# A transformer layer with a permuting mixture of experts on 8 cores: x loaded later, expert results stored in 4 KB runs, a block's operands made on GpSimd, and the last scatter normalised and stored by ACT

## The chip, the cores and the metric
One Trainium2 chip, all 8 cores. Each core works on 4 of the 32 sequences with the same program; nothing passes between cores. The metric is the device time of the slowest core in microseconds (us). Cores 0 to 3 are one die, 4 to 7 the other.

## What is computed
For x of 32 x 2048 x 1024: causal attention with 8 query heads and one key/value head (dimension 128, a sinusoidal encoding added to q and k), projected by Wo, added to x and normalised. Then a mixture of experts in which each of 128 experts takes, from every group of 32 tokens, the one with the highest logit:

```python
x = _layernorm(x + attn(x) @ Wo)
grouped = x.reshape(b, s // 32, 32, d)
logits = einsum('bntd,des->bntes', grouped, Wc) + bc + tie
perm = (logits == max(logits, axis=-3))
permuted = einsum('bntd,bntes->bnesd', grouped, perm)
inner = relu(einsum('bnesd,esdf->bnesf', permuted, W1) + b1)
result = einsum('bnesd,bntes->bntd', einsum('bnesf,esdf->bnesd', inner, W2) + b2, perm)
y = _layernorm(x + result)
```

## The kernel before
**Tiles and stages.** A core has 16 blocks of 512 tokens (4 a sequence, `n`), taken in 4 batches of 4 (`BATCHES`, `s`). Per block: keys, values and queries from xT (unit_k, unit_v, unit_q, L414 to L465), attention (emit_scores L483, emit_pv L514), then `unit_wo` (L593): Wo, the addition of x in a tile `xw`, and the first layer norm. Its normalised rows go, as bf16, into `x2b` and, as f32, back into `xw`, from where POOL issues a store to DRAM (`x_scratch`, the spill, L623); when that has landed, `load_x` (L569) puts x of the next block into the same tile. `gate_half` (L642) computes logits and a one-hot matrix pmT, and its transpose; for the third block of a batch (`lb == 2`) that transpose waits in `pmc`.
For each batch, `e1_phase` (L716) runs by itself on PE: `gather` multiplies x2b by spread-out one-hot operands (`operand`, made by `spread_out`, L636, by multiplying with a mask), 512 columns at a time; ACT or DVE evacuate the result to `gq`; `expert` multiplies with the first expert weights `w1s`. At its end the bias (L787) and ReLU (L799 on ACT, L802 on DVE) write `inr`. The operands of the batch's third block are made at the start of e1_phase from pmc into the tiles `pr` (L728), by DVE.
`unit_e2` (L849) is the second expert product: 8 evacuations fill one 1 MB buffer `rpn` (a ring of two, three in the last batch), and `store` (L870) sends it to DRAM (`rp_scratch`) in two transfers on SP. `unit_scatter` (L913) takes them back: `load_rpe` (L891) loads 1 MB for each tile of 128 tokens, `load_x2f` (L897) the spilled rows, PE brings the results to their tokens, DVE adds and takes statistics (L930, L576, L580), POOL computes scale and offset (L581 to L587), normalises (L939) and issues the store of y (L943).

**What orders the work.** e2 and scatter of batch s run between the attention steps of the following blocks (`FFN_PLACES`, L1004); those of the last batch run at the end, with nothing beside them. Every engine's program is written out by a planner at build time: `Prog.put` (L57) keeps a clock for each engine and a date `P.when[token]` for each result, from given costs; `segment` (L1051) takes at each moment the piece whose inputs are dated earliest. A transfer that has to wait for something is put off: `when_reached` (L286) keeps it until PE's planned clock passes the date of what it waits for (`flush`, L289), and only then is it written into SP's or POOL's program. On the chip each engine goes through its program in order, so an instruction that waits holds up what is behind it, and SP issues all loads and the stores of rpn. At the end of each segment `flush(True)` writes out all that is pending.

Of the kernel before, what the change touches and what calls it, by code (L numbers as in the profile page):

```python
# [129 lines left out]
def build_nc():  # L130
# [462 lines left out]
    def unit_wo(n, t4, half):  # L593
        s, qb = divmod(n, NQB)
        b, ps = mbank()
        for h in range(H):
            t = P.pe(lambda e, h=h: e.matmul(  # L597
                ps, atT[:, h * 512 + t4 * 128: h * 512 + t4 * 128 + 128],
                w_o[:, h * 1024 + half * 512: h * 1024 + half * 512 + 512], start=(h == 0), stop=(h == H - 1)),
                wo_tok + [free[b], at_tok[(n, h)]] if h == 0 else [at_tok[(n, h)]], done=(h == H - 1), cols=512)  # L600
        if t4 == 3 and half == 1:
            at_free[n] = t
        buf = xw[t4]
        free[b] = P.dve(lambda e: e.tensor_tensor(  # L604
            buf[:, half * 512: half * 512 + 512], buf[:, half * 512: half * 512 + 512], ps, ALU.add),
            [xw_tok[(n, t4)], t])
        t1 = layer_norm(buf, t4, free[b], half)
        if half == 0:
            return
        tt = qb * 4 + t4  # L610
        bt = BATCH[n]
        tl = (n - BATCHES[bt][0]) * 4 + t4
        dst = x2b[:, tl * 1024: tl * 1024 + 1024]
        x2b_tok[(n, t4)] = P.pool(lambda e: e.tensor_scalar(
            dst, buf, rsd[t4][:, 1:2], rsd[t4][:, 3:4], ALU.mult, ALU.add), [x2b_free.get(bt - 1), inr_free.get(bt - 1) if tl >= 8 else None, t1],
            cost=1.22)
        t2 = P.pool(lambda e: e.tensor_scalar(  # L617
            buf, buf, rsd[t4][:, 1:2], rsd[t4][:, 3:4], ALU.mult, ALU.add), [x2b_tok[(n, t4)]], cost=1.22)
        stat_free[t4] = t2
        if n == NB - 1:  # L620
            x2f_tok[(LAST, tl)] = t2
            return
        spill_tok[(s, tt)] = P.dma("gpsimd", dx2[s, tt * 128: tt * 128 + 128, :], buf, f"d_sp{t4}", [t2])  # L623
        xw_free[t4] = spill_tok[(s, tt)]
        when_reached([xw_free[t4]], lambda: load_x(n + 1, t4))

# [6 lines left out]

    pmc_free = {}

    def spread_out(dst, src, off, after):  # L636

        return P.dve(lambda e: e.tensor_tensor(
            view(dst, 0, (128, 4), (1, 128)), view(src, off, (0, 4), (1, 128)),
            view(msk, 0, (1, 4), (0, 128)), ALU.mult), [const_tok["msk"]] + list(after), cost=0.5)  # L640

    def gate_half(n, part):  # L642
        bt = BATCH[n]
# [72 lines left out]
    def e1_phase(s, extra=()):  # L716
# [9 lines left out]
        operand = pmd + [pr[i // 2][:, i % 2 * 512: i % 2 * 512 + 512] for i in range(4)] + x2T  # L726
        ready = {k: pmt_tok[blocks[k]] for k in (0, 1, 3)}
        for i in range(4):  # L728
            ready[2] = spread_out(operand[8 + i], pmc, i * 128, [pmt_tok[blocks[2]], pr_free[i // 2]])
        pmc_free[s] = ready[2]  # L730

        def gather(c, k, pair):
# [37 lines left out]
        for i in range(rounds + lag):  # L770
# [7 lines left out]
            for m in range(max(0, i - lag), max(0, i - lag + 1)):  # L778
# [7 lines left out]
                if c1 == 7 and part1 == 1:  # L786
# [5 lines left out]
                    free[r] = v  # L792
                    relus = []
                    for b in range(4):
                        dst = bass.AP(inr.tensor, inr.offset + 32 * b * inr.ap[0][0] + r * 2048 + b * 32,
                                      [[inr.ap[0][0], 32], [128, 16], [1, 32]])
                        src = tmp[b * 32: b * 32 + 32, r * 512: r * 512 + 512].rearrange("p (a g) -> p a g", g=32)
                        if b < 3:
                            relus.append(P.act(lambda e, dst=dst, src=src: e.activation(  # L799
                                out=dst, in_=src, func=AF.Relu), [zero[r], v], cost=0.63))  # L800
# [48 lines left out]
    def unit_e2(s, q, hf, dh):  # L849
# [13 lines left out]
        if ql == 1 and hf == 1 and dh == 1:  # L863
# [4 lines left out]
                inr_free[s] = t  # L868

            def store():  # L870
                for half in range(2):
                    rps_tok[(s, rr)] = P.dma(
                        "sync", bass.AP(drp.tensor, drp.offset + (half * 4096 + rr * 256) * 1024,
                                        [[1024, 128], [128 * 1024, 2], [1, 1024]]),
                        view(rpn[k], half * 1024, (2048, 2), (1, 1024)),
                        f"d_rps{k}", scat_done.get(s - 1, []) + evs)
                rpn_free[k] = rps_tok[(s, rr)]
                if rr == 15:
                    for tt in range(4 if s < LAST else 10):
                        when_reached(all_stored(s) + [rpe_free[tt]], lambda tt=tt: load_rpe(s, tt))  # L880
# [9 lines left out]

    def load_rpe(s, tt):  # L891
        i = rpe_place(s, tt)
        src = bass.AP(drp.tensor, drp.offset + (tt // 8 * 4096 + tt % 8 * 4) * 1024, [[32768, 128], [1, 4096]])
        rpe_tok[(s, tt)] = P.dma("sync", rpl[i], src, f"d_rpe{i}",
                                 all_stored(s) + [rpe_free[i]] + u_free[s], size=1048576)

# [16 lines left out]
    def unit_scatter(s, tt, dh):  # L913
# [22 lines left out]
        if tt % 4 == 3:  # L936
            pmT_free[n] = t
        rpe_free[i] = t
        t2 = P.pool(lambda e: e.tensor_scalar(  # L939
            buf, buf, rsd[stat][:, 1:2], rsd[stat][:, 3:4], ALU.mult, ALU.add), [t1], cost=1.22)  # L940
        stat_free[stat] = t2

        y_tok[(s, tt)] = P.dma("gpsimd", dy[sq, t16 * 128: t16 * 128 + 128, :], buf,  # L943
                               f"d_y{k}" if s < LAST else "d_y_last", [t2])
        ring = 4 if s < LAST else 10
        if s < LAST:
# [24 lines left out]
    def add_block(n):  # L971

        qb = n % NQB
        if 0 < n <= NB:
            chain["WO"] += spread(
                [(lambda: (n - 1, 7) in at_tok and len(wo_tok) == 4, lambda t4=t4: [at_tok[(n - 1, 7)], xw_tok[(n - 1, t4)]],
                  lambda t4=t4, hf=hf: unit_wo(n - 1, t4, hf)) for t4 in range(4) for hf in range(2)],
                n + 0.01, n + (0.35 if qb == 0 else 0.20))
            chain["GATE"] += spread([(lambda: (n - 1, 3) in x2b_tok, pre, go) for go, pre in gate_units(n - 1)],
# [261 lines left out]
```

How the kernel before makes its waits and increments, by code:

```python
    def run(self, name, e):  # L101
        for build, need, sig, n in self.streams[name]:
            if build is None:
                for s, v in need:
                    e.wait_ge(self.sem[s], v)
                continue
            for s, v in need[:-1]:
                e.wait_ge(self.sem[s], v)
            i = build(e)
            if need:
                s, v = need[-1]
                i.wait_op(self.sem[s], v, "sem-ge")
            if sig is not None:
                i.then_inc(self.sem[sig], n)
```

## Time and profile before
| | us |
|---|---|
| median of 3 runs | 1826.83 |
| lowest, highest | 1825.36, 1935.43 |
| the profiled execution | 1834.76 |
| its span (core 2, the slowest) | 1833.2 |
| spans of cores 0 to 7 | 1828.9, 1799.8, 1833.2, 1806.2, 1803.3, 1831.6, 1795.7, 1821.7 |
| busy: PE, DVE, ACT, POOL | 1535.1, 1138.6, 986.9, 523.0 |

The profiled execution is one of its own, so what is worked out from its profile is held against 1834.76 us and not against the median. Matmuls are pipelined and their ends are modelled, so PE's busy time is not PE at its peak. Starts are us from the start of the span. Rows of a stretch give its start and end, its length, the busy us (and the number of instructions) of PE, of PE's weight loads, of DVE, ACT and POOL, then the granted clock of PE as a share of the full 2.4 GHz, the busy share of the DMA engines, and GB/s. In a timeline a row has its start, its length (over all its instructions, from the first to the last), and in brackets the idle time before it and what ended it. The median time from issue to landing was 5.7 us for a store to rp_scratch (512 KB), 11.7 for a load of rpe (1 MB), 8.1 for a load of x and 9.7 for a store of y (512 KB each).

### The profile page before, as it was taken

Reading aid. Unit: us, or ns where it says so; the run is one execution under the profiler, and the core shown is the slowest. Engines: PE = TensorE matmul, PEld = TensorE weight load, DVE = VectorE, ACT = ScalarE, POOL = GpSimd, SP = SyncE. Lnnn points to the kernel's source line nnn. Section 1 sums busy time; section 2 is a strip of 40 time slices with the busy share of each in tenths; the row PEclk is TensorE's granted clock in tenths of the full one; section 3 lists DMA queues with packets and bytes.
Section 4 is the critical chain, followed back from the end, with each engine's and each line's share of the span. In section 5 each row is a group of like instructions: output and inputs, shape, how many; then the busy total and the mean of one; then the engine's idle time right before and its main releaser. Section 6 shows DMA issues by size and latency. Waiting matters only on the chain.

```text
span 1833.2 us, 36120 instructions; the slowest of 8 cores (1795.7 to 1833.2 us)
## 1 busy us (share of the span) xinstructions
PE 1535.1 (84%) x15030; PEld 831.1 (45%) x15296; DVE 1138.6 (62%) x2302; ACT 986.9 (54%) x1416; POOL 523.0 (29%) x906
## 2 busy tenths in 40 slices
PE   4899999899979988888987989878997999776633
PEld 2465666535535555434544645433553646322100
DVE  1565444787555657886654565887655565776745
ACT  3554656376847536265764725357574847156500
POOL 1144040304012154701203062530302134730046
PEclk9999999999999999999999999999999999889855
DMA  8999992436566698943748597953647679868997
GB/s 206 222 137 150 152 199 36 158 119 168 176 195 205 212 296 251 276 153 99 230 140 228 190 259 272 268 202 140 179 150 201 218 227 341 269 233 280 345 271 308
DMA packets 120965, 383.18 MB, mean 209 GB/s; under 512 B 10000, under 2 KB 29488, under 8 KB 107616
## 3 DMA queue, kind: packets, MB, share of 16 engines
q1 hardware_dynamic: 84096, 282.10, 48.8%
q0 software_dynamic: 36560, 97.70, 23.6%
q8 instruction: 120, 1.97, 0.4%
q10 hardware_dynamic: 144, 1.05, 0.2%
q14 instruction: 45, 0.37, 0.1%
HBM read 281.19 MB, written 148.90 MB: 235 GB/s over the span
## 4 chain that ended last, share of the span: by engine, by line
PE 59%; DMA 18%; DVE 10%; ACT 5%; issue 4%; POOL 2%; SPq 2%; POOLq 0%; another core or an unknown queue 0%; DVEq 0%; ACTq 0%
PE X L522 11%; PE X L418 10%; PE S L494 9%; PE X L597 7%; PE X L737 7%; DMA xTb<-xT 5%; DMA rp_scratch<-rpn 5%; DMA rpe<-rp_scratch 4%; PE X L854 3%; PE S L761 3%; ACT pr L501 3%; DVE pTn L541 2%; SPq L95 2%; PE X L456 1%; DMA y<-x2f 1%
## 5 line engine op out<-in xcount | busy, mean ns | idle before, releaser
L501 ACT ACTIVATE pr<-S 128x1024 bf16<-128x1024 f32 (+2 forms) x640 | 563.3, 901 | 322.2 <-PE S L494 316.1
L522 PE MATMUL X<-vS,pr 128*128 128x129 bf16 x4352 | 363.1, 220 | 27.0 <-DVE pTn L541 24.3
L522 PEld LDWEIGHTS X<-vS,pr 128*128 128x128 bf16 x4352 | 286.0, 98 | 148.1 <-DVE pTn L541 54.4
L494 PE MATMUL S<-qT,kT 128*128 128x512 bf16 (+3 forms) x1188 | 321.3, 345 | 12.3 <-DVE e1tmp L787 4.7
L405 ACT CAST rpn<-X 128x512 bf16<-128x512 f32 x280 | 162.2, 590 | 152.5 <-PE X L854 106.7
L597 PE MATMUL X<-w_o,atT 128*128 128x512 bf16 x969 | 231.2, 383 | 9.5 <-ACT rpn L405 5.5
L418 PE MATMUL X<-xTb,w_q 128*128 128x512 bf16 x843 | 202.3, 385 | 7.0 <-ACT atT L405 1.9
L405 ACT CAST gq<-X 128x512 bf16<-128x512 f32 x270 | 153.2, 588 | 95.5 <-PE X L737 70.4
L406 DVE CAST gq<-X 128x512 bf16<-128x512 f32 x242 | 163.9, 689 | 34.6 <-PE S L761 10.6
L425 DVE SCALAR_TENSOR_TENSOR qT<-X,bq_s,pe_s 128x512 bf16<-128x512 f32 x116 | 86.9, 749 | 120.5 <-PE X L418 120.4
L854 PE MATMUL X<-w2s,inr 128*128 128x512 bf16 x358 | 128.2, 382 | 33.2 <-ACT rpn L405 11.0
L509 DVE TENSOR_TENSOR pr<-pr,tri_s 128x256 bf16<-128x256 bf16 x256 | 83.2, 326 | 107.8 <-ACT pr L501 105.4
L597 PEld LDWEIGHTS X<-w_o,atT 128*128 128x128 bf16 x992 | 95.1, 99 | 118.8 <-ACT rpn L405 8.8
L604 DVE TENSOR_TENSOR xw<-xw,X 128x512 f32<-128x512 f32 x124 | 84.5, 681 | 100.9 <-PE X L597 98.3
L406 DVE CAST rpn<-X 128x512 bf16<-128x512 f32 x168 | 113.5, 686 | 50.3 <-PE X L854 22.9
L581 POOL TENSOR_SCALAR rsd<-bag 128x1 f32<-128x1 f32 x128 | 29.1, 227 | 398.1 <-DVE bag L580 372.7
L95 POOL DMA_DIRECT2D xTb<-xT x13 | 12.0, 922 | 415.3 <-PE X L854 218.8
L418 PEld LDWEIGHTS X<-xTb,w_q 128*128 128x128 bf16 x864 | 82.0, 99 | 99.2 <-issue 5.8
L494 PEld LDWEIGHTS S<-qT,kT 128*128 128x128 bf16 x1280 | 102.8, 97 | 44.4 <-DVE e1tmp L787 6.7
L541 DVE TENSOR_TENSOR pTn<-X,rc 128x256 bf16<-128x256 f32 x256 | 108.6, 424 | 8.8
L576 DVE BATCH_NORM_STATS2 bst<-xw 128x6 f32<-128x512 f32 x136 | 94.4, 694 | 7.4 <-POOL xw L617 0.5
L761 PEld LDWEIGHTS S<-gq,w1s 128*32 128x32 bf16 x4096 | 45.4, 96 | 104.4 <-issue 99.0
(137 smaller groups left out, 1959.6 us busy)
## 6 DMA issues: line engine op xcount, KB each, us to landing
rp_scratch<-rpn SPq DMA_DIRECT2D x128, 512.0 KB, 5.7
rpe<-rp_scratch SPq DMA_DIRECT2D x56, 1024.0 KB, 11.7
xw<-x SPq DMA_DIRECT2D x64, 512.0 KB, 8.1
w1s<-cw SPq DMA_DIRECT2D x32, 1024.0 KB, 6.0
x_scratch<-xw POOLq DMA_DIRECT2D x60, 512.0 KB, 8.4
x2f<-x_scratch SPq DMA_DIRECT2D x52, 512.0 KB, 7.3
y<-x2f POOLq DMA_DIRECT2D x52, 512.0 KB, 9.7
w2s<-cw SPq DMA_DIRECT2D x48, 512.0 KB, 4.7
```

What stands on the lines that cost most here:

```text
L405: return P.act(lambda e: e.copy(dst, src), after, cost=act_cost)
L406: return P.dve(lambda e: e.tensor_copy(dst, src), after, cost=dve_cost)
L418: t = P.pe(lambda e, c=c: e.matmul(ps, w_q[:, c * 1024 + h * 128: c * 1024 + h * 128 + 128], xbuf(n)[:, c * 512: c * 512 + 512], start=(c ...
L494: t = P.pe(lambda e, kc=kc, q0=q0, col=col, w=w, slot=slot: e.matmul(S[sl][:, col: col + w], kT[slot][:, (kc % 4) * 128: (kc % 4) * 128 + ...
L501: ex = P.act(lambda e: e.activation(out=pr[pl][:, 0: width], in_=S[sl][:, 0: width], func=AF.Exp, bias=-CSHIFT, scale=SCALE), [pr_free[pl] ...
L522: t = P.pe(lambda e, kc=kc, q0=q0, col=col, sub=sub, c0=c0, slot=slot: e.matmul(PV[sub // 2][:, c0: c0 + 129], pr[pl][:, col + sub * 128 - ...
L541: rc_free[hb] = P.dve(lambda e, hb=hb: e.tensor_tensor(view(pTn[slot], hb * 256, (128, 2), (1, 128)), view(PV[hb], 0, (132, 2), (1, 128)), ...
L576: t = P.dve(lambda e: e.bn_stats(bst[stat][:, half * 6: half * 6 + 6], buf[:, half * 512: half * 512 + 512]), [tok] if half else [tok, sta ...
L597: t = P.pe(lambda e, h=h: e.matmul(ps, atT[:, h * 512 + t4 * 128: h * 512 + t4 * 128 + 128], w_o[:, h * 1024 + half * 512: h * 1024 + half ...
L737: done[j] = P.pe(lambda e, j=j, tt=tt: e.matmul(X[:, j * 512: j * 512 + 512], x2b[:, tt * 1024 + c * 128: tt * 1024 + c * 128 + 128], oper ...
L761: t = P.pe(lambda e, qq=qq, b=b, es=es: e.matmul(S[r // 2][b * 32: b * 32 + 32, (r % 2) * 512 + qq * G: (r % 2) * 512 + qq * G + G], w1s[c ...
L854: t = P.pe(lambda e: e.matmul(ps, inr[:, (q * 2 + hf) * 128: (q * 2 + hf) * 128 + 128], w2[:, ql * 1024 + dh * 512: ql * 1024 + dh * 512 + ...
```

## The change
Five edits. (1) After the spill is issued, its date in the planner is put 25 us (blocks 0 to 2) or 15 us later, so the load of x behind it is written into SP's program later; a unit of Wo is now open only once its load of x has been written. (2) ReLU reads its input at every second element, so that the two halves of a buffer hold alternate groups; `store` becomes one transfer of 1 MB with 4 KB runs, and load_rpe reads 8 KB runs at a pitch of 128 KB instead of 64 KB. (3) The four operations that make the third block's operands go from DVE to POOL, and the planned cost of spread_out is 0.7 instead of 0.5. (4) In the last batch's scatter ACT normalises instead of POOL, and (5) ACT's queue issues the store of y.

```diff
@@ -621,6 +621,8 @@
             x2f_tok[(LAST, tl)] = t2
             return
         spill_tok[(s, tt)] = P.dma("gpsimd", dx2[s, tt * 128: tt * 128 + 128, :], buf, f"d_sp{t4}", [t2])
+        P.when[spill_tok[(s, tt)]] += 25.0 if n < 3 else 15.0
         xw_free[t4] = spill_tok[(s, tt)]
         when_reached([xw_free[t4]], lambda: load_x(n + 1, t4))
@@ -633,11 +635,11 @@
     pmc_free = {}
-    def spread_out(dst, src, off, after):
-        return P.dve(lambda e: e.tensor_tensor(
+    def spread_out(dst, src, off, after, put=None):
+        return (put or P.dve)(lambda e: e.tensor_tensor(
             view(dst, 0, (128, 4), (1, 128)), view(src, off, (0, 4), (1, 128)),
-            view(msk, 0, (1, 4), (0, 128)), ALU.mult), [const_tok["msk"]] + list(after), cost=0.5)
+            view(msk, 0, (1, 4), (0, 128)), ALU.mult), [const_tok["msk"]] + list(after), cost=0.7)
     def gate_half(n, part):
         bt = BATCH[n]
@@ -726,7 +728,7 @@
         operand = pmd + [pr[i // 2][:, i % 2 * 512: i % 2 * 512 + 512] for i in range(4)] + x2T
         ready = {k: pmt_tok[blocks[k]] for k in (0, 1, 3)}
         for i in range(4):
-            ready[2] = spread_out(operand[8 + i], pmc, i * 128, [pmt_tok[blocks[2]], pr_free[i // 2]])
+            ready[2] = spread_out(operand[8 + i], pmc, i * 128, [pmt_tok[blocks[2]], pr_free[i // 2]], P.pool)
         pmc_free[s] = ready[2]
         def gather(c, k, pair):
@@ -792,9 +794,11 @@
                     free[r] = v
                     relus = []
                     for b in range(4):
                         dst = bass.AP(inr.tensor, inr.offset + 32 * b * inr.ap[0][0] + r * 2048 + b * 32,
-                                      [[inr.ap[0][0], 32], [128, 16], [1, 32]])
-                        src = tmp[b * 32: b * 32 + 32, r * 512: r * 512 + 512].rearrange("p (a g) -> p a g", g=32)
+                                      [[inr.ap[0][0], 32], [256, 8], [128, 2], [1, 32]])
+                        src = bass.AP(tmp.tensor, tmp.offset + 32 * b * tmp.ap[0][0] + r * 512,
+                                      [[tmp.ap[0][0], 32], [64, 8], [1, 2], [2, 32]])
                         if b < 3:
                             relus.append(P.act(lambda e, dst=dst, src=src: e.activation(
                                 out=dst, in_=src, func=AF.Relu), [zero[r], v], cost=0.63))
@@ -868,12 +872,11 @@
                 inr_free[s] = t
             def store():
-                for half in range(2):
-                    rps_tok[(s, rr)] = P.dma(
-                        "sync", bass.AP(drp.tensor, drp.offset + (half * 4096 + rr * 256) * 1024,
-                                        [[1024, 128], [128 * 1024, 2], [1, 1024]]),
-                        view(rpn[k], half * 1024, (2048, 2), (1, 1024)),
-                        f"d_rps{k}", scat_done.get(s - 1, []) + evs)
+                rps_tok[(s, rr)] = P.dma(
+                    "sync", bass.AP(drp.tensor, drp.offset + 8 * rr * 65536,
+                                    [[2048, 128], [4 * 65536, 2], [1, 2048]]),
+                    rpn[k].rearrange("p (a d) -> p a d", a=2),
+                    f"d_rps{k}", scat_done.get(s - 1, []) + evs, size=1048576)
                 rpn_free[k] = rps_tok[(s, rr)]
                 if rr == 15:
                     for tt in range(4 if s < LAST else 10):
@@ -890,7 +893,7 @@
     def load_rpe(s, tt):
         i = rpe_place(s, tt)
-        src = bass.AP(drp.tensor, drp.offset + (tt // 8 * 4096 + tt % 8 * 4) * 1024, [[32768, 128], [1, 4096]])
+        src = bass.AP(drp.tensor, drp.offset + tt * 4096, [[65536, 128], [1, 4096]])
         rpe_tok[(s, tt)] = P.dma("sync", rpl[i], src, f"d_rpe{i}",
                                  all_stored(s) + [rpe_free[i]] + u_free[s], size=1048576)
@@ -936,11 +939,16 @@
         if tt % 4 == 3:
             pmT_free[n] = t
         rpe_free[i] = t
-        t2 = P.pool(lambda e: e.tensor_scalar(
-            buf, buf, rsd[stat][:, 1:2], rsd[stat][:, 3:4], ALU.mult, ALU.add), [t1], cost=1.22)
+        if s == LAST:
+            t2 = P.act(lambda e: e.activation(
+                out=buf, in_=buf, func=AF.Identity, bias=rsd[stat][:, 3:4], scale=rsd[stat][:, 1:2]), [t1], cost=1.1)
+        else:
+            t2 = P.pool(lambda e: e.tensor_scalar(
+                buf, buf, rsd[stat][:, 1:2], rsd[stat][:, 3:4], ALU.mult, ALU.add), [t1], cost=1.22)
         stat_free[stat] = t2
-        y_tok[(s, tt)] = P.dma("gpsimd", dy[sq, t16 * 128: t16 * 128 + 128, :], buf,
+        y_tok[(s, tt)] = P.dma("gpsimd" if s < LAST else "scalar", dy[sq, t16 * 128: t16 * 128 + 128, :], buf,
                                f"d_y{k}" if s < LAST else "d_y_last", [t2])
         ring = 4 if s < LAST else 10
         if s < LAST:
@@ -973,7 +981,7 @@
         qb = n % NQB
         if 0 < n <= NB:
             chain["WO"] += spread(
-                [(lambda: (n - 1, 7) in at_tok and len(wo_tok) == 4, lambda t4=t4: [at_tok[(n - 1, 7)], xw_tok[(n - 1, t4)]],
+                [(lambda t4=t4: (n - 1, 7) in at_tok and len(wo_tok) == 4 and (n - 1, t4) in xw_tok, lambda t4=t4: [at_tok[(n - 1, 7)], xw_tok[(n - 1, t4)]],
                   lambda t4=t4, hf=hf: unit_wo(n - 1, t4, hf)) for t4 in range(4) for hf in range(2)],
                 n + 0.01, n + (0.35 if qb == 0 else 0.20))
             chain["GATE"] += spread([(lambda: (n - 1, 3) in x2b_tok, pre, go) for go, pre in gate_units(n - 1)],
```

## Rows read from the trace of the kernel before
**Rows 1.** Busy time of the engines in stretches of core 2.
```profile
786.00:848.00 62.00, 52.97 (x1153) 21.84 (x1173) 51.97 (x80) 46.20 (x80) 3.90 (x4) 0.92 0.37 131
...
1686.00:1750.00 64.00, 33.16 (x114) 10.31 (x115) 36.69 (x60) 31.61 (x62) 0.00 (x0) 0.86 0.98 318
```
**Rows 2.** Waits of SP's queue: us in total, times, longest.
```profile
SPq L95 <- DMA x_scratch<-xw: 425.5, 56, 79.2
```
**Rows 3.** Idle time of PE before L854 and what ended it.
```profile
  DMA w2s<-cw: 1.7, 2
```
**Rows 4.** Timelines of SP and PE: start, us, instruction.
```profile
459.12 8.67 SPq L95 DMA_DIRECT2D xw<-x  x2
...
1529.44 10.34 SPq L95 DMA_DIRECT2D xw<-x  x3
1550.30 8.72 SPq L95 DMA_DIRECT2D rpe<-rp_scratch  x3
...
1566.04 3.06 PE L597 MATMUL S<-w_o,atT 128*128 128x512 bf16 x7 [0.22 <-issue]
```
**Rows 5.** The same for four stretches of core 2, then three of core 3.
```profile
1722.00:1726.00 4.00, 3.10 (x12) 0.98 (x11) 3.59 (x7) 3.16 (x7) 0.00 (x0) 1.00 1.03 383
1706.00:1720.00 14.00, 10.07 (x36) 3.01 (x35) 10.76 (x18) 8.74 (x18) 0.00 (x0) 1.00 1.04 341
1765.00:1790.00 25.00, 11.12 (x50) 2.13 (x50) 15.92 (x28) 0.00 (x0) 16.55 (x32) 0.50 1.00 322
1800.00:1812.00 12.00, 6.12 (x33) 1.22 (x30) 8.71 (x16) 0.00 (x0) 9.53 (x20) 0.50 1.01 422
...
1722.00:1726.00 4.00, 0.00 (x0) 0.00 (x0) 0.00 (x0) 0.00 (x0) 0.00 (x0) 0.50 0.36 91
1706.00:1720.00 14.00, 7.13 (x26) 2.28 (x25) 9.93 (x16) 8.21 (x16) 0.00 (x0) 0.93 1.06 343
1765.00:1790.00 25.00, 12.75 (x56) 2.34 (x55) 16.35 (x29) 0.00 (x0) 18.23 (x36) 0.50 1.00 333
```
**Rows 6.** Chain and timeline around 532 us: start, us, what.
```profile
532.28 16.41 DMA rp_scratch<-rpn
...
548.77 1.07 ACT L405 CAST rpn<-X 128x512 bf16<-128x512 f32 x2 [5.66 <-DMA rp_scratch<-rpn]
549.41 0.61 PE L854 MATMUL X<-w2s,inr 128*128 128x512 bf16 x1 [2.92 <-ACT rpn L405]
```
**Rows 7.** Durations by line: ns min/median/max, first and last start.
```profile
L802 DVE TENSOR_SCALAR inr<-e1tmp x16: 423/424/1065, 418.1 to 1681.6; 32x512 bf16<-32x512 f32 x16
...
L939 POOL TENSOR_SCALAR x2f<-x2f,rsd x52: 1194/1195/2747, 641.4 to 1772.5; 128x1024 f32<-128x1024 f32 x52
```
**Rows 8.** Timeline at the start of the second batch's e1_phase.
```profile
780.03 0.66 POOL L95 DMA_DIRECT2D y<-x2f  x1 [0.30 <-POOL x2f L939]
...
787.96 2.48 DVE L638 TENSOR_TENSOR pr<-pmc,msk_s 128x512 bf16<-128x512 bf16 x4
...
790.63 1.93 PE L737 MATMUL X<-pr,x2b 128*128 128x512 bf16 x4
```
**Rows 9.** Timeline at the start of the last e1_phase.
```profile
1616.55 2.75 POOL L939 TENSOR_SCALAR x2f<-x2f,rsd 128x1024 f32<-128x1024 f32 x1
...
1619.89 1.89 PE L737 MATMUL X<-pr,x2b 128*128 128x512 bf16 x4 [6.66 <-DVE pr L638]
...
1623.28 1.34 PE L737 MATMUL X<-pmd,x2b 128*128 128x512 bf16 x4
1623.39 0.66 POOL L95 DMA_DIRECT2D y<-x2f  x1 [0.30 <-POOL x2f L939]
...
1626.54 1.07 ACT L405 CAST gq<-X 128x512 bf16<-128x512 f32 x2 [2.37 <-DMA y<-x2f]
```
**Rows 10.** Timeline at the end of the last scatter.
```profile
1822.61 0.66 POOL L95 DMA_DIRECT2D y<-xw  x1 [0.30 <-POOL xw L939]
...
1826.42 0.66 POOL L95 DMA_DIRECT2D y<-xw  x1 [0.30 <-POOL xw L939]
```

## Prediction
> **What bounds the kernel now.** I read the spans of the cores first, then busy time by stage, the waits, the chain, and the timelines of the places that the change touches. The slowest core spans 1833.2 us, and the profiled execution's own time is 1834.76: 1.6 us lie around the span. The two undisturbed runs beside it took 1825.36 and 1826.83 us. I make the sum against 1834.76 and lay its difference on 1826.83, 7.9 us below. Three kinds of stage matter. In the attention blocks PE is the bound. In e1_phase it is the evacuation of PSUM: from 786 to 848 us DVE works 51.97 of 62 us and ACT 46.20 [rows 1]. From 1686 us on it is the transfers: the DMA share is 0.98 [rows 1] to 1.00 [rows 5], and PE, after long waits, is granted a clock of 0.50, its 1.2 GHz level, without being what is waited for. So some 147 us of 1833 are DMA bound, and there only fewer or faster bytes or a shorter last chain count.
>
> **x asked for later.** The 64 loads of x stay; the planner dates the spill that each waits for 15 or 25 us later, so the load stands later in SP's program. SP waited 425.5 us for spills [rows 2]: much, but what counts is who stood behind. At 459.12 us two loads of x held SP for 8.67 us [rows 4] with a load of w2s behind them. Yet PE waited for w2s only 1.7 us in the whole program [rows 3]: a ring of two w2s buffers hides it, and w1s is loaded 20 us ahead. I take 2 us gained. End of gain: one such hold of 8.67 us reaching PE in full, 9 us. End of loss: block 15. Its last three loads of x went out from 1529.44 over 10.34 us, so the last lands near 1548 (8.1 us is the page's median), and its use (WO) starts at 1566.04 [rows 4]. Of the 18 us of slack the change takes 10 to 15, and the loads may then stand behind the rpe loads that hold SP for 8.72 us from 1550.30 [rows 4]: 1559 and two or three issues and 8 us make 1568 to 1572, at most 6 us late. The other blocks have over 40 us of slack.
>
> **Results in 4 KB runs.** Each 1 MB buffer leaves by one store with runs of 4 KB instead of two of 512 KB with 2 KB runs: 64 issues on SP instead of 128. The loads of rpe keep 8 KB runs, at twice the pitch. What do longer runs bring? While cores 2 and 3 both stored in 2 KB runs they moved 341 and 343 GB/s, together 684. While both scattered (8 KB reads, 4 KB writes of y) they moved 322 and 333, together 655 [rows 5]. So beside a busy neighbour longer runs are no faster. When core 3 fell to 91 GB/s, core 2's 2 KB stores rose to 383, and alone in the last scatter it moved 422 [rows 5]. So they may bring 10%, but only alone. The store stage is 64 us: 10% is 6 us, the upper end; a third, 2 us, is what I take, since core 3 is busy nearly throughout.
> In the other batches a store meets the casting load of xT once: one landed only after 16.41 us, ACT waited 5.66 us for it and PE 2.92 behind ACT [rows 6]. The same place in the next two batches is milder. All three in full would give 9 us, the upper end; a store that is sped up, not freed, a third of that: 3 us. The Trainium skill, page "DMA: Bandwidth & Descriptors", section "Queues, rings and completion order", says that each DMA engine takes turns between its queues by the packet. By that rule a longer packet buys the store a larger share beside the casting load, and by it alone, with the share doubled, these three places would give the 9 us; no run here shows it yet.
> The price is in ReLU, whose input is now read at every second element. DVE takes 423 ns for 512 columns [rows 7], less than the 0.62 us apart of its spreads of as many [rows 8], so a faster mode may be lost: 0.2 us a piece, four a batch, the first ahead of the next stage and the others beside its work: 0.5 us lost in all (0 to 4).
>
> **GpSimd makes the third block's operands.** DVE loses four instructions, 2.48 us a batch [rows 8]; POOL gains four. No row shows a wide POOL operation with two inputs. From below: 1.195 us for 1024 columns of one input [rows 7] makes 0.6 for 512. From above: the same operation beside a hindering one took 2.747 [rows 7]. I take 1.2, because two inputs of 512 columns are as many elements read as in that row: 4.8 us for four. The Trainium skill, "GPSIMD Engine Reference", section "3.1 Elementwise — side-by-side cycle accounting", measured 4497 ns for a two-input operation of 2048 columns; an estimate from it is 1.12 us for 512, and the term below would be 4.2 instead of 4.6.
> First three batches: POOL's last work ends at 780.7 and the operands are used at 790.63 [rows 8], 9.9 us later, which hides 4.8. DVE starts its evacuations 2.48 us sooner; ACT shares them, so about half comes through: 1.3 us, three times, 3.9 gained (0 to 7.4).
> Last batch: POOL is the late engine. Batch 2's last tiles stand in its program ahead of the four. Before, DVE made the operands and PE went on at 1619.89, while POOL's normalisation took 2.75 us instead of 1.2 [rows 9]. (The Trainium skill, "SBUF — State Buffer", section "Who interferes with whom", says that a DVE instruction with two SBUF inputs holds off a GpSimd one that reads SBUF; this row agrees.) After, that collision is gone: POOL's last y issue (1623.39 plus 0.66) ends 1.55 us earlier, at 1622.5, and the four end at 1627.3. From there PE took 3.4 us (1619.89 to 1623.28) to the next chunk's gathers and 0.4 more to the evacuation: 1631.1. Before, that evacuation started at 1626.54, held back by a y store [rows 9]. So the last e1_phase comes 4.6 us later (4D - 0.2 for a duration D: 2.2 and 10.8 at the ends). The y store's hold hides 3.3 us of the move, no more.
>
> **Last scatter.** A tile moves 1.5 MB, at 422 GB/s 3.7 us; POOL's stores of y were 3.8 us apart [rows 10]. So both were about equally late, and taking POOL out leaves the transfers. What shortens is the chain behind the last tile: POOL's issue of 0.66 us [rows 10] becomes ACT's, perhaps half of it, and the normalisation leaves a queue that has no slack. No row has ACT's time for it; 1.195 us is taken for it too. 0.5 us gained (0 to 3).
>
> **Sum.** -2 (x) -2 -3 +0.5 (runs) -3.9 +4.6 (operands) -0.5 (end) = -6.3 us: 1834.8 becomes 1828.5, and on the scale of the median 1820.5.
>
> **Rivals.** (1) POOL's queue decides: slower than before. Place: the start of the last e1_phase. An operation costs 2.4 us, near the hindered one, so +9.4, and nothing else gives anything: 1836. With the other gains whole (10.9 us) it turns the sum from D = 2.8 us on, with half of them from 1.4. For: the tail of batch 2 ends in POOL's queue [rows 9]. Against: DVE's evacuations read PSUM, so little hinders POOL then.
> (2) The runs decide: 10% everywhere, beside the neighbour too. 67.1 MB at 341 GB/s are 197 us. The last quarter, 49 us, is all on the path and gives 4.9; of the other 148, half is: 7.4. With +0.5 and the other terms (-1.8): -13.6, 1813. For: 383 against 422 [rows 5]. Against: 684 against 655.
> (3) SP decides: the holds kept rpe, x2f and w2s late. The 9 us end instead of 2, and as much again in the scatter tails: -6.3 -7 -9 = -22.3, 1804.5. For: 425.5 us [rows 2]. Against: PE's 1.7 us [rows 3].
> (4) x comes 6 us late in block 15 instead of a gain of 2: +1.7, 1828.5.
>
> **Chances.** Forecast 0.50, (1) 0.14, (2) 0.14, (3) 0.12, (4) 0.10. The range, 1799 to 1838, takes in all of them with a few us for their bounds. Faster or slower by over 2%, about what a measurement of this kernel can tell from no change, needs 36.5 us. Below 1790 only (2) and (3) together come near: 0.06. Above 1863 two losses must meet: 0.04. Within: 0.90.
>
> **What would show it.** Right: 64 stores of 1024 KB; a last store stage still of 58 to 61 us at some 340 GB/s; four POOL operations of 1.1 to 1.3 us a batch, and PE waiting for them at the last e1_phase only; SP's wait for spills far below 425 us with PE no better for it. Wrong: a store stage under 55 us (2); PE waiting clearly less in the scatter blocks (3); POOL operations over 1.7 us (1); WO of block 15 waiting for x (4); a time outside 1799 to 1838.

## Result and the profile after

The changed kernel takes 0.9908 of the time before [0.9881, 0.9934]: 17 us less (12 to 22), 1809.15 and 1813.57 us beside 1825.36, 1826.83 and 1829.25. Two more executions of the changed kernel (1904.21 and 1961.58 us) and one of the kernel before (1935.43) are left out, because one die ran at a lower granted clock in them. A second measurement on another chip gave 0.9893 [0.9873, 0.9913]. I forecast 1820.5, 6.3 us less, in a range of 1799 to 1838. The side and the range were right; the gain was more than twice what I forecast.

The profiled execution of the changed kernel took 1813.57 us, its span is 1812.0 (core 6). The page has the same stages and the same bounds. What it shows of the edits at once is the queues, and the DMA issues by tile (count, KB each, median us from issue to landing):

```profile
DMA packets 103556, 383.17 MB, mean 211 GB/s; under 512 B 8976, under 2 KB 28464, under 8 KB 90208
...
q1 hardware_dynamic: 66688, 282.09, 47.2%
q0 software_dynamic: 34256, 89.31, 21.8%
q10 hardware_dynamic: 2448, 9.44, 1.3%
...
rp_scratch<-rpn SPq DMA_DIRECT2D x64, 1024.0 KB, 6.9
```

There are 17,400 fewer packets for the same bytes, 64 stores of 1024 KB, and on ACT's queue (q10) 9.44 MB where the page before has 1.05: the 16 last stores of y. Next, busy time in the last store stage of core 6 (first store of rpn at 1670.3 us, first load of rpe at 1736.6), the answer to [rows 1]; below it SP's waits, the answer to [rows 2]:

```profile
1670.00:1736.00 66.00, 34.19 (x113) 10.70 (x114) 35.86 (x58) 30.85 (x61) 0.00 (x0) 0.83 0.98 312
```
```profile
SPq L95 <- DMA x_scratch<-xw: 220.5, 18, 77.2
```

On this core the stage is no faster than core 2's before (318 GB/s, [rows 1]). The mean of eight cores is 329 GB/s before and 338 and 334 in the changed kernel's two profiles: 2 to 3% more, where rival (2) wanted 10. SP waits 205 us less for spills. Below are two operations that the trace before did not show, the third block's operands on POOL and the normalisation on ACT, and then ReLU with its input at every second element (least, median and most ns of one, then first and last start):

```profile
L640 POOL TENSOR_TENSOR pr<-pmc,msk_s x16: 1031/1034/1054, 360.5 to 1608.4; 128x512 bf16<-128x512 bf16 x16
```
```profile
L944 ACT ACTIVATE x2l<-x2l,rsd x8: 1240/1240/1241, 1764.4 to 1791.4; 128x1024 f32<-128x1024 f32 x8
```
```profile
L806 DVE TENSOR_SCALAR inr<-e1tmp x16: 423/423/1195, 420.9 to 1664.6; 32x512 bf16<-32x512 f32 x16
```

POOL's operation takes 1.034 us (I took 1.2), and ReLU on DVE still 423 ns, as in [rows 7]. The start of the last e1_phase on core 6, the answer to [rows 9]:

```profile
1604.74 0.66 POOL L95 DMA_DIRECT2D y<-x2f  x1 [0.30 <-POOL x2f L947]
1605.43 4.03 POOL L640 TENSOR_TENSOR pr<-pmc,msk_s 128x512 bf16<-128x512 bf16 x4
1609.51 1.89 PE L739 MATMUL X<-pr,x2b 128*128 128x512 bf16 x4 [8.58 <-POOL pr L640]
```

The four operations stand behind POOL's last y issue, and PE waits for them, as the prediction had it: PE's first use starts 4.77 us after that issue starts, where before it came 3.5 us ahead of it (1619.89 against 1623.39). PE waited there before, too, 6.66 us behind DVE [rows 9]. At the second batch nothing waits: POOL's four start at 778.50 and PE uses them at 791.42.

**Where the time went.** One core's span hides what another gives, so I read one mark for each stage in all eight cores and took means: POOL's first memset of `inr` in each e1_phase, the first store of rpn in the last batch, the first load of rpe after it, the end. The values are us, in one profiled execution each; the two columns to the right are experiments below. The last three columns were taken on other chips than the first two, and the execution profiled before is itself 7.9 us above its kernel's median, so a difference of 1 or 2 us in a row says little.

| stage | before | changed | changed, again | cost alone | all but edit (3) |
|---|---|---|---|---|---|
| start to batch 0 | 416.1 | 414.1 | 418.7 | 416.1 | 416.8 |
| to batch 1 | 417.1 | 413.2 | 414.7 | 415.0 | 415.5 |
| to batch 2 | 424.8 | 417.9 | 418.1 | 422.4 | 424.7 |
| to batch 3 | 399.9 | 395.7 | 397.3 | 395.2 | 400.5 |
| to the first store | 13.3 | 13.0 | 13.1 | 12.9 | 12.9 |
| last store stage | 60.6 | 59.4 | 59.8 | 60.4 | 60.5 |
| last scatter | 83.3 | 79.2 | 79.9 | 84.0 | 78.7 |

Most of it comes in the stretches between the e1_phases, to which I had given 5 us in all (3 for the meetings, 2 for x) besides three times 1.3 at their starts; 3.4 to 4 us come in the last scatter, to which I had given 0.5.

### The profile page after: what moved, and what is told of

It is laid out like the page before. It is cut to its first block, busy times and chain, and to the rows that moved or that the text cites. A ratio compares the mean times of both kernels' runs of the same rounds, so it can differ in the third digit from the quotient of the medians.

```text
span 1812.0 us, 36051 instructions; the slowest of 8 cores (1774.0 to 1812.0 us)
## 1 busy us (share of the span) xinstructions
PE 1537.6 (85%) x15028; PEld 832.0 (46%) x15296; DVE 1139.0 (63%) x2301; ACT 1001.7 (55%) x1417; POOL 509.6 (28%) x890
## 3 DMA queue, kind: packets, MB, share of 16 engines
q10 hardware_dynamic: 2448, 9.44, 1.3%
## 4 chain that ended last, share of the span: by engine, by line
PE 62%; DMA 17%; DVE 10%; ACT 5%; issue 3%; POOL 1%; SPq 1%; DVEq 0%; POOLq 0%; ACTq 0%
PE X L522 11%; PE X L418 11%; PE S L494 10%; PE X L597 9%; PE X L739 6%; DMA rp_scratch<-rpn 4%; DMA xTb<-xT 4%; DMA rpl<-rp_scratch 3%; PE X L858 3%; PE S L763 3%; ACT pr L501 2%; DVE pTn L541 2%; PE X L443 2%; PE X L456 2%; DMA w1s<-cw 1%
## 5 line engine op out<-in xcount | busy, mean ns | idle before, releaser
L522 PE MATMUL X<-vS,pr 128*128 128x129 bf16 x4352 | 364.1, 220 | 28.5 <-DVE pTn L541 27.4
L405 ACT CAST rpn<-X 128x512 bf16<-128x512 f32 x268 | 154.0, 589 | 141.1 <-PE X L858 107.6
L406 DVE CAST gq<-X 128x512 bf16<-128x512 f32 x247 | 167.9, 691 | 42.1 <-PE X L739 22.4
L406 DVE CAST rpn<-X 128x512 bf16<-128x512 f32 x180 | 121.9, 687 | 55.2 <-PE X L858 26.5
L858 PE MATMUL X<-w2s,inr 128*128 128x512 bf16 x349 | 125.2, 381 | 23.3 <-ACT rpn L405 8.7
```

Source lines behind the costliest of these rows:

```text
L405: return P.act(lambda e: e.copy(dst, src), after, cost=act_cost)
L406: return P.dve(lambda e: e.tensor_copy(dst, src), after, cost=dve_cost)
L522: t = P.pe(lambda e, kc=kc, q0=q0, col=col, sub=sub, c0=c0, slot=slot: e.matmul(PV[sub // 2][:, c0: c0 + 129], pr[pl][:, col + sub * 128 - ...
L858: t = P.pe(lambda e: e.matmul(ps, inr[:, (q * 2 + hf) * 128: (q * 2 + hf) * 128 + 128], w2[:, ql * 1024 + dh * 512: ql * 1024 + dh * 512 + ...
```

## Experiments

Ratios are to the kernel before on the same chip, 95% interval; 0.1% is 1.8 us. First each edit alone.

**Edit (1) alone: x asked for later, with the condition on Wo's units.**
```diff
+        P.when[spill_tok[(s, tt)]] += 25.0 if n < 3 else 15.0
```
(The hunk on Wo's units is as above.)

> The kernel before with edit (1) alone: the spill dated 25 or 15 us later, and Wo open only once its load of x is written. The recorded sum expects 2 us gained (ratio 0.999). The rival that SP's holds kept the work of the batches late expects most of the measured 17 us here: 10 us or more (0.9945 or less), with the stretches between the e1 phases of the three middle batches each 3 to 6 us shorter.

1.0037 [1.0016, 1.0059]: 3 to 11 us lost, where I forecast 2 gained. One place is in the trace, early in the program, on its slowest core (2), DVE and PE:

```profile
166.90 0.69 DVE L604 TENSOR_TENSOR xw<-xw,X 128x512 f32<-128x512 f32 x1 [4.85 <-DMA xw<-x]
167.64 0.60 PE L556 MATMUL X<-ident_s,pTn 128*128 128x128 bf16 x4 [2.80 <-DVE xw L604]
```

x itself is late there: DVE waits 4.85 us for it and PE 2.80 behind DVE. In the kernel before, DVE of core 2 waits for x once, 1.8 us at 236 us, with nobody behind; but core 1 waits 6.20 us there (at 237.00), and PE 2.52 behind it. A second place is the last block:

```profile
1588.01 1.14 PE L654 MATMUL X<-ident_s,x2b 128*128 128x128 bf16 x9 [6.48 <-POOL x2b L614]
```

Before, this wait is 2.64 us (at 1587.91). On the mean of eight cores PE waits 7.2 us for x2b instead of 3.2, and 34.9 for rpe instead of 30.8. Yet PE's waits of all kinds add up to no more than before (238 us against 245), so waits don't carry the loss.

What differs is PE's granted clock. In the timed executions on this chip its mean over the cores is 0.946 with (1) alone (11 executions, none above 0.9485) and 0.951 in the kernel before (26, none below 0.9489), and the mean span is 1812.2 us against 1807.2. One place, core 2 ahead of the third e1_phase, first before, then with (1) alone:

```profile
1202.00:1210.00 8.00, 5.71 (x53) 3.17 (x50) 7.04 (x18) 3.25 (x6) 5.62 (x12) 1.00 0.81 308
```
```profile
1202.00:1210.00 8.00, 6.39 (x43) 3.44 (x42) 6.83 (x18) 2.87 (x6) 5.63 (x13) 0.50 0.84 314
```

PE runs there at its 1.2 GHz level instead of 2.4. In the 4 us ahead it was busy for 2.74 us, before for 3.30. To add this up I weighted PE's busy time, in steps of 1 us up to the last e1_phase, by the share of the clock that was not granted. On the mean of eight cores that makes 32.3 us with (1) alone and 22.8, 24.5 and 24.5 with the other edits alone, all on this chip. That is 8 us more, enough for the whole loss. (In the profile of the kernel before it is 27.4.) In the changed kernel it is 23.0 and 25.6, so there (1) doesn't cost it. Why the clock falls with this order of work no run shows.

**Edit (3) alone: operands on POOL, cost 0.7.**
```diff
-            ready[2] = spread_out(operand[8 + i], pmc, i * 128, [pmt_tok[blocks[2]], pr_free[i // 2]])
+            ready[2] = spread_out(operand[8 + i], pmc, i * 128, [pmt_tok[blocks[2]], pr_free[i // 2]], P.pool)
```


> The kernel before with edit (3) alone: the third block's operands on POOL, in all four batches. The recorded sum expects 3.9 gained in three batches and 4.6 lost in the last: +0.7 us (1.0004), the stretch of the last batch longer, the others shorter. The rival that DVE's relief comes through in full expects 5 to 7 us gained (0.997), and the last batch unchanged.

0.997 [0.9953, 0.9987]: 2 to 9 us gained, where my terms came to a loss of 0.7.

**Edit (2) alone: 4 KB runs.** (The three hunks on ReLU, `store` and `load_rpe` shown above.)

> The kernel before with edit (2) alone: ReLU reads every second element, one store of 1 MB with 4 KB runs, rpe at twice the pitch. The recorded sum expects 4.5 us gained (0.9975), 2 of them in the last store stage, none in the last scatter. The rival that the longer runs decide expects 10 us or more (0.9945 or less), with the last store stage 5 us shorter and each of the three middle batches 2 to 3 us.

0.9992 [0.9974, 1.001]: 0.9 us gained where I forecast 4.5, though the interval reaches from a gain of 5 to a loss of 2. The store stage is 59.7 us instead of 60.6. PE's idle time behind ACT's evacuations (released by "ACT rpn") in the three stretches with the meeting of [rows 6] (500 to 580, 920 to 1000, 1345 to 1425), mean of eight cores, goes from 6.8, 6.4 and 5.8 us to 5.4, 5.6 and 5.2: 2.8 us, the term of 3 that I took.

**Edits (4) and (5) alone: ACT in the last scatter.**
```diff
+        if s == LAST:
+            t2 = P.act(lambda e: e.activation(
+                out=buf, in_=buf, func=AF.Identity, bias=rsd[stat][:, 3:4], scale=rsd[stat][:, 1:2]), [t1], cost=1.1)
...
-        y_tok[(s, tt)] = P.dma("gpsimd", dy[sq, t16 * 128: t16 * 128 + 128, :], buf,
+        y_tok[(s, tt)] = P.dma("gpsimd" if s < LAST else "scalar", dy[sq, t16 * 128: t16 * 128 + 128, :], buf,
```


> The kernel before with edits (4) and (5) alone: ACT normalises and issues the stores of y in the last scatter. The recorded sum expects 0.5 us gained (0.9997): the transfers set the pace and only the last chain shortens. The rival that POOL's pace held the last scatter up expects about 4 us (0.998), all of it between the first load of rpe and the end, which after the whole change is 4 us shorter on the mean of the cores.

0.9981 [0.9962, 0.9999]: the last scatter is 78.5 us instead of 83.3.

The four singles add up to 0.9980, the whole gives 0.989 to 0.991. So parts are worth more together than alone, and the next experiments take one edit at a time out of the changed kernel.

**The changed kernel once more.** No edit; it is the measure for the three that follow.

> The changed kernel itself, again, on the same chip as the runs beside it, so that the leave-one-out kernels have a base: 0.991 of the kernel before, if the first measurement holds. The four edits alone gave +6.6, -5.0, -0.9 and -3.0 us in the fast runs, together -2.3; if they simply added up, this would be 0.9987.

0.9893 [0.9873, 0.9913].

**All but (1).** Wo's condition is taken out, too.
```diff
-        P.when[spill_tok[(s, tt)]] += 25.0 if n < 3 else 15.0
```


> The changed kernel without edit (1): x dated as before, in 4 KB runs, with the operands on POOL and ACT's last scatter. If the later date of x costs in company what it costs alone (+6.6 us), this is 6 to 7 us faster than the changed kernel, 0.9875 of the kernel before. If its worth depends on the rest (it makes room on SP that only the single longer stores can use), this is 6 to 12 us slower than the changed kernel, about 0.995.

0.9905 [0.9882, 0.9928]: in company (1) costs nothing; it may give 2 us, which these intervals don't settle.

**All but (2).** ReLU, `store` and `load_rpe` as before.

> The changed kernel without edit (2): two stores of 512 KB with 2 KB runs. If the pair of x and runs carries the surplus, this loses 10 us or more against the changed kernel and stands at 0.997. If edit (2) is worth what it was alone, it loses 1 to 4 us and stands at 0.992 to 0.993.

0.9906 [0.9888, 0.9924], with a store stage of 60.9 us against 59.8.

**All but (4) and (5).** Normalisation and y's issue back on POOL.

> The changed kernel without edits (4) and (5): POOL normalises and issues the last y. Alone they gave 3.0 us, all behind the first load of rpe if POOL's pace was the cause. Additive: 3 to 4 us slower than the changed kernel, about 0.993. If the surplus comes through POOL's queue (its operands beside its last scatter), more than 8 us.

0.9917 [0.99, 0.9934], with a last scatter of 83.7 us against 79.9.

Against 0.9893 the three lose 2.2, 2.4 and 4.4 us, none of it clear of the intervals. The surplus had to hang on (3).

**All but (3).** Operands on DVE, cost 0.5.
```diff
-            view(msk, 0, (1, 4), (0, 128)), ALU.mult), [const_tok["msk"]] + list(after), cost=0.7)
+            view(msk, 0, (1, 4), (0, 128)), ALU.mult), [const_tok["msk"]] + list(after), cost=0.5)
```


> The changed kernel without edit (3): DVE makes the operands, planned at 0.5 as before. Additive: edit (3) alone gave 5.0 us, so this is 5 to 6 us slower than the changed kernel, 0.992. If edit (3) is what turns the later x from a loss into a gain, the loss of x comes back too: 12 to 16 us slower, 0.996 to 0.998 of the kernel before.

0.9977 [0.9963, 0.9991]: without (3) some 15 of 19 us are gone. The wait for x2b is back, and of the size that (1) alone has; on its slowest core:

```profile
1594.32 1.14 PE L654 MATMUL X<-ident_s,x2b 128*128 128x128 bf16 x9 [6.43 <-POOL x2b L614]
```

The changed kernel, measured again, has 2.68 us there, at 1571.38: Wo of the last block starts at 1550.64 in it, at 1550.29 with (3) alone, at 1563.47 with (1) alone, at 1569.84 with all but (3), and at 1566.04 before [rows 4]. So (1) and (3) meet in the order of the last attention block: the longer wait for x2b is there only where x is asked for later and the cost is 0.5. The clock goes the same way. Its mean in the timed executions is 0.947 without (3) (12, none above 0.9484) and 0.950 in the kernel before on the same chip (16, none below 0.9487). PE's busy time weighted as above is 30.6 us, against 27.3, 23.3 and 23.7 in the three programs below, profiled on that chip with the cost at 0.7.

**The planned cost alone.** The kernel before, operands still on DVE, with only the number that the planner gets.
```diff
-            view(msk, 0, (1, 4), (0, 128)), ALU.mult), [const_tok["msk"]] + list(after), cost=0.5)
+            view(msk, 0, (1, 4), (0, 128)), ALU.mult), [const_tok["msk"]] + list(after), cost=0.7)
```


> The kernel before with nothing but the planned cost of a spread at 0.7 instead of 0.5 us: no instruction changes its engine, only the written order moves. If edit (3) is worth what POOL takes from DVE, this is 1.000. If its gain is one of order (PE's due pieces fall elsewhere, since 0.68 us is what the operation takes), this gives 3 to 5 us, 0.9975, as edit (3) alone did.

0.9941 [0.9922, 0.9959]: 7 to 14 us from one number that computes nothing, more than all of edit (3) gives. `spread_out` has two uses, and the number stands for 64 operations a core; they took 0.68 us each on DVE (median), so 0.7 is also the truer number. Here is what it does. PE at the end of the second expert product of batch 0, core 2, kernel before:

```profile
536.29 0.39 PE L854 MATMUL X<-w2s,inr 128*128 128x512 bf16 x1 [0.57 <-DVE xw L604]
536.52 1.89 PE L597 MATMUL X<-w_o,atT 128*128 128x512 bf16 x8
538.25 0.38 PE L854 MATMUL X<-w2s,inr 128*128 128x512 bf16 x1
539.19 0.39 PE L854 MATMUL X<-w2s,inr 128*128 128x512 bf16 x1 [0.57 <-DVE xw L604]
539.42 1.89 PE L597 MATMUL X<-w_o,atT 128*128 128x512 bf16 x8
541.14 0.38 PE L854 MATMUL X<-w2s,inr 128*128 128x512 bf16 x1
542.09 0.39 PE L854 MATMUL X<-w2s,inr 128*128 128x512 bf16 x1 [0.57 <-DVE xw L604]
...
549.41 0.61 PE L854 MATMUL X<-w2s,inr 128*128 128x512 bf16 x1 [2.92 <-ACT rpn L405]
```

The same place with the cost at 0.7, core 2:

```profile
538.58 0.39 PE L854 MATMUL X<-w2s,inr 128*128 128x512 bf16 x1 [0.57 <-DVE xw L604]
538.80 1.89 PE L597 MATMUL X<-w_o,atT 128*128 128x512 bf16 x8
540.53 0.38 PE L854 MATMUL X<-w2s,inr 128*128 128x512 bf16 x1
541.48 0.39 PE L854 MATMUL X<-w2s,inr 128*128 128x512 bf16 x1 [0.57 <-DVE xw L604]
541.70 5.34 PE L597 MATMUL X<-w_o,atT 128*128 128x512 bf16 x24
548.12 0.61 PE L854 MATMUL X<-w2s,inr 128*128 128x512 bf16 x2 [1.07 <-DMA w2s<-cw]
```

Before, eight matmuls of Wo and two of the second expert product take turns; at each turn PE waits 0.57 us until DVE has evacuated Wo's bank and 0.4 to 1.5 more for ACT's evacuation, and one of the turns falls on the store of [rows 6] (2.92 us). With 0.7 the planner writes three groups of Wo in one run (24 matmuls in 5.34 us) and keeps the expert product for later. On the mean of eight cores PE's idle time in the stretches 500 to 580, 920 to 1000 and 1345 to 1425 us falls from 14.4, 13.8 and 13.4 to 10.9, 11.0 and 10.7: 9.0 of the 11 us that the whole measures. The changed kernel, measured again, has 10.5, 10.5 and 10.3, that is 10.3 us less.

All 14 profiles bear this out. The five with the cost at 0.5 have 38.5 to 41.6 us in the three stretches together, the nine with 0.7 have 30.3 to 32.6. On core 2, PE changes directly between Wo and the second expert product 70 or 71 times with 0.5 and 58 or 59 times with 0.7, whatever the other edits. The kernel before is the highest of its five; against the next, at 40, the cost alone gives 7 us instead of 9. Only one other number was tried: whether a cost between or above gives the same order, or 0.7 was a lucky one, these runs don't show.

**The best of both.** The changed kernel with blocks 0 to 2's dates left alone and operands on DVE in the last batch only (cost 0.7 throughout).
```diff
-        P.when[spill_tok[(s, tt)]] += 25.0 if n < 3 else 15.0
+        P.when[spill_tok[(s, tt)]] += 0.0 if n < 3 else 15.0
...
-            ready[2] = spread_out(operand[8 + i], pmc, i * 128, [pmt_tok[blocks[2]], pr_free[i // 2]], P.pool)
+            ready[2] = spread_out(operand[8 + i], pmc, i * 128, [pmt_tok[blocks[2]], pr_free[i // 2]], P.pool if s < LAST else None)
```


> The changed kernel with two places taken back: the spill's date is moved only from block 3 on, and in the last batch DVE makes the third block's operands. First theory: the later x costs 2 to 3 us in the first stretch (kernels with it reach the first memset of inr at 417.9 us on the mean, without it at 415.1), and POOL's queue makes the last e1 start 4 to 6 us late; then this is 4 to 8 us faster than the changed kernel, 0.986, with the first stretch near 415 and the stretch before the last memset at 393 instead of 397. If both places are hidden elsewhere it equals the changed kernel, 0.989.

0.9886 [0.9869, 0.9902]: the fastest of all, though not told apart from 0.9893. At the last e1_phase of its slowest core (6) DVE makes the operands while POOL is still at batch 2's tiles:

```profile
1600.95 3.28 DVE L639 TENSOR_TENSOR pr<-pmc,msk_s 128x512 bf16<-128x512 bf16 x4
```
```profile
1604.30 1.04 PE L738 MATMUL X<-pr,x2b 128*128 128x512 bf16 x4 [1.43 <-DVE pr L639]
```

PE waits 1.43 us instead of 8.58, and the stage up to batch 3's mark is 394.1 us against 397.3. The wait for x in the early block is milder (PE 0.3 us on the mean of eight cores instead of 2.4), but on the slowest core it is still 1.66. It isn't the date's alone: with the cost at 0.7 and no date moved DVE also waits 3.58 us for x there, at 163.99.

**POOL issues y, ACT normalises.** Edit (5) taken back out of the changed kernel, (4) kept.
```diff
-        y_tok[(s, tt)] = P.dma("gpsimd" if s < LAST else "scalar", dy[sq, t16 * 128: t16 * 128 + 128, :], buf,
+        y_tok[(s, tt)] = P.dma("gpsimd", dy[sq, t16 * 128: t16 * 128 + 128, :], buf,
```


> The changed kernel with edit (5) alone taken back: ACT normalises the last tiles, POOL issues the stores of y. If POOL's time per tile (3.8 us before) was the limit, the 1.2 us that ACT takes from it suffice: equal to the changed kernel. If it is the issue itself (POOL's 0.66 us and its descriptors), it loses the 2.6 us that both edits together were worth: 0.991 to 0.992, and the stretch from the first load of rpe to the end is 82 us or more instead of 79.9.

0.9931 [0.991, 0.9951], no better than with both taken back (0.9917, on another chip): what ACT brings hangs on the issue, not on the normalisation. POOL's work for one tile at the end of the kernel before (core 2, alone by then) looks like this:

```profile
1815.75 0.22 POOL L581 TENSOR_SCALAR rsd<-bag 128x1 f32<-128x1 f32 x1 [0.42 <-DVE bag L580]
1816.05 0.57 POOL L583 TENSOR_TENSOR rsd<-rsd,mhalf 128x1 f32<-128x1 f32 x1
1816.70 0.19 POOL L585 TENSOR_TENSOR rsd<-bag,rsd 128x1 f32<-128x1 f32 x1
1816.98 0.24 POOL L587 TENSOR_SCALAR rsd<-rsd 128x1 f32<-128x1 f32 x1
1817.32 1.19 POOL L939 TENSOR_SCALAR xw<-xw,rsd 128x1024 f32<-128x1024 f32 x1
1818.81 0.66 POOL L95 DMA_DIRECT2D y<-xw  x1 [0.30 <-POOL xw L939]
```

That is 3.07 us of work and the gaps between them, in a period of 3.80 us: at the next tile POOL waits for nothing. In the changed kernel, measured again, ACT's stores are 3.70 us apart, POOL waits 2.24 us a tile, and the DMA engines are full:

```profile
1790.00:1802.00 12.00, 6.62 (x31) 1.29 (x30) 8.15 (x16) 4.58 (x4) 3.60 (x12) 0.50 1.02 425
```

But in the kernel before they are as full while the loads last (422 GB/s at a share of 1.01 from 1800 to 1812 us, [rows 5]; the last load lands at 1819.3). And with POOL issuing but not normalising the stores are still 3.75 us apart. So POOL's pace was not the limit. Over all profiles the last scatter, on the mean of eight cores, took 80.7 to 84.0 us in the seven in which POOL issues y (mean 82.7) and 78.5 to 80.5 in the seven with ACT's queue (mean 79.5). I cut it at the landing of the last load (us, mean of seven profiles):

| part of the last scatter | POOL issues y | ACT issues y |
|---|---|---|
| first load of rpe issued to last load landed | 68.7 | 69.4 |
| to the end of DVE's last statistics | 3.8 | 3.8 |
| to the issue of the last y | 3.5 | 2.8 |
| to the end of the program | 6.8 | 3.5 |

The loads run no slower beside POOL. All of the difference lies behind the last tile, and most of it behind the last issue. What stands there is the instruction DRAIN that closes every engine's program; POOL's is the longest. Before (core 2), with ACT normalising and POOL issuing (core 1), and in the changed kernel (core 6):

```profile
L1152 POOLq DRAIN  x1: 6554/6554/6554, 1826.4 to 1826.4; - x1
```
```profile
L1157 POOLq DRAIN  x1: 6546/6546/6546, 1810.0 to 1810.0; - x1
```
```profile
L1160 POOLq DRAIN  x1: 4856/4856/4856, 1806.9 to 1806.9; - x1
```

Where POOL issues the last y, its drain starts with that issue, at 1826.4 before, and the span ends at 1833.2, although the store landed after 3.0 us. Where ACT issues it, POOL's drain is 1.7 us shorter and starts ahead of ACT's last normalisation (1806.9 against 1807.24), so most of it is hidden. Why the drain takes so long no run shows.

## Why the prediction was right, and where its sizes were off

**Cause.** The side was right and the range held; the sum was short by 11 us. The main missing term is the planner's order. That the time came out inside the range is in part luck, since 7 to 14 us came from a place that no term and no rival named.

**Operands: -3.9 + 4.6 forecast.** The loss came as told: an operation of 1.034 us instead of 1.2, standing behind the last y issue, makes by my formula 4D - 0.2 = 3.9 us, and cost alone against edit (3) alone differ by 0.29%, 5.3 us (on two chips, give or take 4.6). PE's idle time between the marks of batches 2 and 3 agrees: 48.8 us in the changed kernel and 45.1 with DVE in the last batch. (A slip in the prediction: by its own rows the y store's hold hides 2.9 us of the move, not 3.3; the term doesn't use it.) The gain failed in its cause. I had let DVE's relief of 2.48 us a batch come through by half, and no run separates what that relief gives. The runs show the number in the planner doing it: "the planned cost of spread_out is 0.7 instead of 0.5" stands in the diff, and I priced it at nothing and named no cover for it. It gives 7 to 14 us, with 7 to 9 us seen as PE's idle time in three stretches. That is the step that failed.

**x: -2 forecast.** Alone it loses 3 to 11 us, in company it is worth nothing that these runs can tell. The reading that SP's holds hardly reach PE was right: SP's wait for spills fell from 425.5 to 220.5 us with no gain to be seen. The bound of loss was looked for in block 15, which never waits for x. "The other blocks have over 40 us of slack" failed: DVE waits 5.65 us for x at 166.56 us in the changed kernel, and it waited 6.20 at 237.00 on core 1 already before, which one core's trace didn't show me. Rival (4) had the right mechanism in the wrong block. By the reckoning above most of the loss is another: with the cost at 0.5 PE is granted a lower clock, a price that no term named.

**Runs: -2 -3 +0.5 forecast.** Sizes right as far as they can be seen: 1 us in the store stage, 2.8 us in the meetings, nothing on DVE for ReLU, and 0.03 us on each of ACT's. The whole edit is within the measurement. Rival (2) fell with a store stage of 59.4 us. The Trainium skill, page "DMA: Bandwidth & Descriptors", section "Queues, rings and completion order", would have the store's share beside a casting load grow with its packets; PE's wait there did shrink, by 2.8 us and not by the 9 that I put on that rule. The casting load of xT stands on POOL's queue and not on SP's, where the text ahead of the prediction puts all loads.

**End: -0.5 forecast.** It gives about 3 us (4.4 by the ratios with and without it, 3.2 by the marks). The mechanism was the right one: both were about equally late, the transfers set the pace with and without POOL, and the chain behind the last tile shortened. Its size was wrong: that chain, from the landing of the last load to the end, went from 14.0 to 10.1 us. I priced the issue alone, half of 0.66 us, and left out what stands behind it: the last issue on POOL is 6.8 us ahead of the end of the program, that on ACT's queue 3.5.

**Rivals (1) and (3).** (1) needed operations over 1.4 to 2.8 us; they take 1.03. (3) needed PE to wait less in the scatter blocks. PE's waits for rpe and rpl are unchanged over eight cores (47.8 us before, 46.8 and 48.4 in the changed kernel's two profiles), so it fell too.

**The sum again.** On the mean of eight cores, the changed kernel measured again has 10.4 us less of PE's idle time than the profile before (235.1 against 245.5), 1.8 less lost to the clock (25.6 against 27.4) and 3.8 less behind the last load: 16.0 in all, for a mean span shorter by 13.6. For its first profile the same three are 16.0, 4.4 and 3.8, 24.2 for 22.6; for the cost alone 11.1 for 9.1. So the account closes within 2.5 us.

**Open.** The timed executions on one chip have a mean of the cores shorter by 14.6 us and a slowest core shorter by 19.0, because the cores also end closer together (16.5 us between the slowest and the mean instead of 20.9); what brings them closer I don't know. Nor do the runs show why the clock falls with (1) and the cost at 0.5, or what a third value of the cost would give.

## What to carry to other kernels

Where a planner writes the order, a cost is part of the change: price the new order or try the number by itself first, since 0.2 us on an instruction that isn't even moved gave more here than moving it. Compare the planned costs with the durations in the trace first: 0.5 stood where 0.68 was measured. A move of work to an idle engine is safe where its queue is empty, and late where its last old work ends just ahead of the need; decide it batch by batch. A wait of 425 us on a queue engine is worth only what stands behind it. A loss with no more waiting than before can be the clock: compare it, too. And read the end of a program behind the last landing, where an engine's closing instruction can be what everything waits for.

## What the runs showed of the hardware

A core alone in the last scatter moved 422 GB/s at a DMA share of 1.01 while POOL normalised and issued, and 425 at 1.02 with ACT doing both. Single issues of y took 0.66 us on POOL and 0.34 on ACT's queue. The DRAIN that closes POOL's program took 6.55 us where POOL had just issued the last store of y and 4.86 where its last work was a small operation; ACT's, behind its own last issue of y, took 0.15 (changed kernel, core 6). In 1202 to 1210 us of core 2, PE was granted 1.00 before and 0.50 with edit (1) alone. ReLU from f32 at every second element took DVE 423 ns as before, while ACT went from 628 to about 660. ACT's normalisation of 128x1024 f32 took 1.240 us, no faster than POOL's 1.195, and POOL's two-input operation of 128x512 in bf16 1.034. On core 6 of the program with DVE's operands in the last batch, one of POOL's normalisations took 2.27 us while DVE made them, as 2.75 before.
